# A four-layer graph network: half of layer 2's node blocks carried out in the update stage, the edge features and the carried sums kept in DRAM

## The chip, the cores and the metric

The kernel runs on one core of a Trainium2 chip. The metric is the time on the device in microseconds (us). The core has five engines with an instruction stream each (TensorE or PE, VectorE or DVE, ScalarE or ACT, GpSimd or POOL, SyncE or SP) and 16 DMA engines, on which transfers run that the other engines issue. The engines wait for one another by semaphores that the program sets.

## The reference

There are N = 100000 nodes and E = 25000 edges, sorted by their target `dst`; every feature vector has D = 96 float32 numbers. Four layers follow one another. Each one normalizes the node table, applies relu to it, and adds its result to `x`:

```python
edge_index = jnp.stack([src, dst])
h = relu(layernorm(x)); x = x + L0(h, edge_index)                 # degrees, scatter-add
h = relu(layernorm(x)); x = x + L1(h, edge_index, edge_attr_17)   # node and edge products
h = relu(layernorm(x)); x = x + L2(h, edge_index, edge_attr_4)
h = relu(layernorm(x)); x = x + L3(h, edge_index, edge_attr_96)   # attention over edges
```

The change touches layer 2 above all:

```python
def _mlp(h, W, b, gamma, beta):
    h = relu(h @ W + b)
    mu = mean(h, axis=0); var = mean(square(h - mu), axis=0)
    return gamma * (h - mu) * rsqrt(var + EPS) + beta
node_feat = _mlp(x, W_node, ...)             # over all nodes
edge_feat = _mlp(edge_attr, W_edge, ...)     # over all edges, 4 numbers in each
message = _mlp(concat([x[row], x[col], edge_feat]), W_msg, ...)
return segment_sum(message, col, N) + node_feat
```

Each `_mlp` takes a mean and a variance over all rows, so its product has to be complete before it can be scaled: node and edge product are made in earlier stages, and the message's scaling is known only when all messages have been made.

## The kernel before, in words

**Tiles.** 125 edges make a tile (one on each partition), four tiles a *group* of 500 edges (GE), and there are GR = 50 groups. The node table is cut into NB = 98 *node blocks* of 1024 rows, as [128 partitions x 768] with the rows across, or as [96 x 1024] when turned. The program is a sequence of stages; each is written for each engine apart, as a pipeline over the groups (`pipeline(eng, items, depth, step)`), in which `at` is a step, `at.back(k)` the group of k steps before, and buffers are rings of R = 4 or of 2. `ready`, `landed` and `free` are waits: for a result, for a transfer, and for a buffer's last use.

**Sums over edges with one target.** Inside a tile a matrix product with a matrix of equal targets adds them up. A target can run on from one tile into the next; what a tile takes over from its neighbours is called its *carry*. A short *carry block* behind the message stage and behind the attention stage (`carry_block`) makes for each of the 200 tiles a row of sums that comes from the left, and behind the message stage one from the right too. The class `Totals` then adds it to the edges: `pick_first` (DVE, line 917) multiplies `first_row` and `last_row`, which mark a tile's edges that share its first or last target, with `tile_sel`, which picks one tile out of 100; `place` (PE, line 929) makes the matrix product with the carries; `add` (DVE) adds the result.

**The stages, in order.** *Layer 0*: degrees, then for each group a gather (L513), factors, sums and a scatter-add by GpSimd (L531); in the same steps the product of `edge_attr_4` with W_edge, of which only the statistics are kept (`efs`). *Layer 1*: edges, then a node stage. In the node stage relu of the node product of layer 2 is stored, turned, as `f_table`. *Message stage* (L1575 to L1790): step by step, for one group:

- SP loads the targets as `l_row` (L1582) and `edge_attr_4` as `l_e` (L1585), GpSimd gathers the rows of `src` (L1502);
- DVE normalizes (L1506 to L1520), PE turns the rows (L1683), turns `l_e` (L1689) and multiplies it with W_edge (L1715), ACT applies relu, PE makes the message product (L1702 to L1704), turns it (L1711) and sums it over equal targets (L1722);
- DVE makes the rows on which the sums will be put, `l_base`, and SP stores them as `keep_rows` (L1603), 187.5 KB.

Into the same step two node blocks are woven: SP loads f (L1595, [96 x 1024]) and x (L1598), ACT scales f (L1622), PE turns it by eight transposes in two halves (L1672), DVE adds it to x (L1746), SP stores the block to `out` (L1590). The 98 blocks are done after 49 steps.

*Update stage* ("l2b", L1818 to L1870): SP loads a group's `keep_rows` as `l2b_keep` (L1824), DVE and PE bring the carries (`Totals`), DVE scales the sums, now that the message's mean and variance are known, and adds them to the kept rows (L1870); SP stores the new rows to `keep_rows` (L1829) and GpSimd scatters them into `out` (L1841). *Attention stage* (layer 3), a carry block, and the *final stage* ("l3b"), with `Totals` again and a scatter by GpSimd (`send`, L945).

**Order.** Each engine's order is written out by hand: the position of `turn_rows(...)`, `affine_of(...)` and the edge work in the step sets it. SP issues its transfers in the order of its step on one queue, q1; what GpSimd issues is on q0.

## Time and profile before

| | us |
|---|---|
| median of 3 runs | 3949.3 (3939.67 to 3961.84) |
| profiled execution, its own time | 3961.03 |
| span of its trace | 3959.3 |
| layer-0 stage, 235 to 912 | 677.0 |
| message stage, 2101 to 2787.2 | 686.2 |
| carry block behind it, 2787.2 to 2802.6 | 15.4 |
| update stage, 2802.6 to 3163 | 360.4 |
| attention stage, 3163 to 3625 | 462.0 |
| carry block behind it | 8.8 |
| final stage, 3633.8 to 3959.3 | 325.5 |

The stages stand one behind the other, with a barrier between them, so what one of them gains or loses is gained or lost in the whole. The mean granted TensorE clock of the span is 0.779 of full speed (1.0 is 2.4 GHz, 0.5 is 1.2 GHz). PE is busy 79% of the span, DVE 76%, GpSimd 61%, ACT 40%, and none of these shares says which one sets the pace of a stage.

### The profile page before, as it was taken

How to read it: one execution, taken by the hardware profiler on the slowest of the kernel's cores; microseconds unless marked ns; L12 is line 12 of the kernel's file. 1: busy time of each engine (PE TensorE's matmuls, PEld its weight loads, DVE VectorE, ACT ScalarE, POOL GpSimd, SP SyncE). 2: the span in 40 equal slices, each digit the busy share in tenths (PEclk: the TensorE clock that was granted, in tenths of full speed). 3: DMA queues.
4: the chain of work that ended last, by engine and by line, in shares of the span. 5: the costliest groups of instructions: out<-in, count | busy, mean ns of one | idle time of the engine just before them, and what ended most of it. 6: DMA issues, size and time to landing. Idle time of an engine off the chain costs nothing. (4 is left out here: it accounts for less than half of the span.)

```text
span 3959.3 us, 72294 instructions
## 1 busy us (share of the span) xinstructions
PE 3140.8 (79%) x18155; PEld 2478.0 (63%) x18155; DVE 2997.5 (76%) x11055; ACT 1595.7 (40%) x3321; POOL 2401.9 (61%) x1828
## 2 busy tenths in 40 slices
PE   6668788875997888888885889888899778887554
PEld 1357677663665666656553566566799767777553
DVE  8868888865885999999985676667577578886554
ACT  0012222223443888888873444444000056663000
POOL 3588877877886777753234333332377765553887
PEclk9978888876777999999996777777555578886555
DMA  9546565573333777776656877777233232221221
GB/s 323 151 103 121 115 125 115 115 79 70 78 78 81 217 222 222 225 213 204 206 169 163 218 225 224 220 224 214 64 83 82 70 87 74 75 73 36 58 59 45
DMA packets 588161, 547.10 MB, mean 138 GB/s; under 512 B 431720, under 2 KB 477558, under 8 KB 587251
## 3 DMA queue, kind: packets, MB, share of 16 engines
q1 hardware_dynamic: 377425, 383.32, 35.4%
q0 software_dynamic: 185600, 85.32, 13.0%
q10 hardware_dynamic: 24994, 77.00, 5.5%
q14 instruction: 105, 0.86, 0.1%
q8 instruction: 37, 0.61, 0.1%
HBM read 334.92 MB, written 249.89 MB: 148 GB/s over the span
## 5 line engine op out<-in xcount | busy, mean ns | idle before, releaser
L1502 POOL DMA_INDIRECT l_x<-x_table,l_idx x200 | 246.6, 1233 | 421.9 <-issue 390.7
L531 POOL DMA_INDIRECT x_table<-l_tot,l_to x200 | 404.6, 2023 | 108.3 <-issue 55.8
L1261 POOL DMA_INDIRECT edge_rows<-x_table,dst_i x200 | 242.3, 1211 | 284.9 <-SPq L1233 200.2
L626 PEld LDWEIGHTS l_plook<-deg_h,l_hot 128*125 128x125 f16 x3200 | 313.7, 151 | 87.9 <-issue 87.5
L1841 POOL DMA_INDIRECT out_dram<-edge_rows,end_i x200 | 264.4, 1322 | 151.5 <-issue 141.3
L1502 POOL DMA_INDIRECT l_x<-out_dram,l_idx x200 | 245.7, 1229 | 181.5 <-issue 173.8
L626 PE MATMUL l_plook<-deg_h,l_hot 128*125 128x196 f16 x3200 | 322.9, 268 | 37.9 <-DVE l_sq L751 25.2
L513 POOL DMA_INDIRECT l_x<-in_x_dram,dst_i x200 | 249.5, 1248 | 139.0 <-DMA l_x<-in_x_dram,dst_i 74.9
L945 POOL DMA_INDIRECT out_dram<-l3b_o,l3b_idx x200 | 251.5, 1257 | 116.7 <-DVE l3b_o L2081 61.5
L1337 PE MATMUL n_pt<-ident,n_c 128*96 128x128 f32 x1566 | 209.8, 278 | 126.5 <-ACT n_c L1315 122.3
L1315 ACT ACTIVATE n_c<-n_x,n_shift,n_rstd 128x96 f32<-128x96 f32 (+1 forms) x783 | 290.2, 458 | 10.8 <-DVEq L1412 10.8
L1010 POOL DMA_INDIRECT l_x<-x_table,l_idx x200 | 250.4, 1252 | 69.4 <-issue 51.0
L1248 POOL DMA_INDIRECT agg_table<-edge_rows,end_i x200 | 238.1, 1191 | 78.7 <-issue 75.0
L287 ACT ACTIVATE l_w<-l_w,eps_col 125x8 f32<-125x8 f32 (+1 forms) x150 | 44.1, 294 | 566.5 <-DVE l_w L272 566.3
L929 PE MATMUL l3b_pcar<-carry,l3b_pick 100*125 100x104 f32 x800 | 183.2, 423 | 110.8 <-DVE l3b_pick L917 110.8
L1337 PEld LDWEIGHTS n_pt<-ident,n_c 128*96 128x96 f32 x1566 | 171.1, 129 | 152.7 <-ACT n_c L1315 97.7
L638 PE MATMUL l_ptot<-l_msg,l_same 125*125 125x96 f32 x1000 | 162.0, 334 | 120.2 <-ACT l_msg L584 120.2
L929 PEld LDWEIGHTS l3b_pcar<-carry,l3b_pick 100*125 100x125 f32 x800 | 171.6, 329 | 122.4 <-DVE l3b_pick L917 97.7
L1362 PEld LDWEIGHTS n_pz<-WsT,n_h 97*128 97x128 f32 x1566 | 209.9, 195 | 54.0 <-issue 3.7
L638 PEld LDWEIGHTS l_ptot<-l_msg,l_same 125*125 125x125 f32 x1000 | 153.0, 245 | 128.1 <-ACT l_msg L584 82.8
L1622 ACT ACTIVATE n_fa<-n_ft,node_ac 96x1024 f32<-96x1024 f32 x98 | 121.3, 1238 | 237.3 <-DMA n_ft<-f_table 124.0
L1272 ACT ACTIVATE n_h<-n_pt 96x512 f32<-96x512 f32 (+1 forms) x392 | 208.7, 584 | 19.3 <-PE n_pt L1337 18.5
(290 smaller groups left out, 8635.4 us busy)
## 6 DMA issues: line engine op xcount, KB each, us to landing
n_x<-x_table SPq DMA_DIRECT2D x194, 384.0 KB, 3.2
x_table<-in_x_dram SPq DMA_DIRECT2D x16, 2343.8 KB
n_ag<-agg_table SPq DMA_DIRECT2D x97, 384.0 KB, 4.6
x_table<-n_x SPq DMA_DIRECT2D x97, 384.0 KB
f_table<-n_f ACTq DMA_DIRECT2D x97, 384.0 KB, 4.0
n_ft<-f_table SPq DMA_DIRECT2D x97, 384.0 KB
out_dram<-n_x SPq DMA_DIRECT2D x97, 384.0 KB
agg_table<-zeros ACTq DMA_DIRECT2D x48, 768.0 KB
```

What stands on the lines that cost most here:

```text
L513: pool.indirect_dma_start(X[:, t, :], None, A["x"], bass.IndirectOffsetOnAxis(ap=dst_i[:, t:t + 1], axis=0)).then_inc(s_gat[g % R], 16)
L531: pool.indirect_dma_start(x1, bass.IndirectOffsetOnAxis(ap=to[g % R][:, u:u + 1], axis=0), TOT[g % R][:, u, :], None, compute_op=ALU.add). ...
L626: last = pe.matmul(plook[0:EP, u, k * LH:(k + 1) * LH], H[:, k, j, u * EP:(u + 1) * EP], deg_h[:, s, j, :], start=(j == 0 and s == 0), sto ...
L638: last = pe.matmul(ptot[k][:, i * D:(i + 1) * D], S[k][:, tri(j) + i * EP:tri(j) + (i + 1) * EP], MSG[k][:, j, :], start=(j == i), stop=(j ...
L929: last = pe.matmul(self.pcar[k][:, u * self.w:(u + 1) * self.w], self.pick[k][:, 2 * i + h, u, :], what[:, h, 0:self.w], start=(i == 0 and ...
L945: pool.indirect_dma_start(table, bass.IndirectOffsetOnAxis(ap=idx[at.slot][:, u:u + 1], axis=0), rows[at.slot][:, u, :], None, bounds_chec ...
L1010: pool.indirect_dma_start(X[at.slot][:, u, :], None, x1, bass.IndirectOffsetOnAxis(ap=idx[at.slot][:, u:u + 1], axis=0)).then_inc(s_gat[at ...
L1261: pool.indirect_dma_start(U[:, t, 0:D], None, x2, bass.IndirectOffsetOnAxis(ap=dst_i[:, t:t + 1], axis=0)).then_inc(s_xd, 16)
L1315: last = act.activation(C1[T][0:P, g, :], X[o.slot][0:P, g, :], ACT.Relu, bias=shift[T][0:P, g:g + 1], scale=norm[T].rstd[0:P, g:g + 1])
L1337: last = pe.transpose(p[:, g // 4, (g % 4) * P:(g % 4 + 1) * P], C[at.pair()][0:P, g, :], ident[0:P, 0:P])
L1502: pool.indirect_dma_start(X[at.slot][:, u, :], None, table, bass.IndirectOffsetOnAxis(ap=idx[at.slot][:, u:u + 1], axis=0)).then_inc(s_gat ...
L1841: pool.indirect_dma_start(out, bass.IndirectOffsetOnAxis(ap=end_i[:, t:t + 1], axis=0), U[:, t, 0:D], None, bounds_check=top, oob_is_err=F ...
```

## The change

1. *Layer-0 stage.* `efs`, relu of the product of `edge_attr_4` and W_edge, gets two buffers, and ACT stores it to a new table `ef_table` in DRAM (187.5 KB for a group), one step after it is made.
2. *Message stage.* The load of `edge_attr_4`, its transposes, the product with W_edge and two activations are gone. SP loads `ef_table` instead (`l_ef`, [96 x 500]). Each step has one node block in place of two, blocks 0 to 47 (HN = 48).
3. *Update stage.* The other 50 node blocks are done here, one in each step: two loads and a store by SP, the scaling by ACT, eight transposes by PE, two adds by DVE. GpSimd's scatter waits for `s_blocks` as well, up to a number that it loads from `need_blocks`, so that no edge is written before its node's block is stored.
4. *Carries.* The carry blocks store the carries to `carry_table`, and the first one stores `first_row` and `last_row` as `side_table`. `Totals` (update and final stage) has SP load two rows of each table for a group (one row in the final stage), and `place` is a product with a contraction over these two rows; the picks of DVE and `tile_sel` are gone.

```diff
+    HN = GR // R * R
...
+    ef_table = internal("ef_table", GR * D, GE)
+    side_table = internal("side_table", 2, E)
+    carry_table = [internal(f"carry_table{k}", 2, ET * (D + HEADS)) for k in range(2)]
...
-                            free(act, s_efs, oo, 1)
-                            act.activation(efs[:, :], pef[:, 0:GE], ACT.Relu).then_inc(s_efr, 1)
+                            free(act, s_efs, oo, 2)
+                            if not (oo.fixed and oo.n < 2):
+                                act.wait_ge(s_eft[oo.pair()], 16 * (half_count(oo) - 1))
+                            act.activation(efs[oo.pair()][:, :], pef[:, 0:GE], ACT.Relu).then_inc(s_efr, 1)
...
+                        o = at.back(3)
+                        if is_item(o, GR):
+                            ready(act, s_efr, o)
+                            act.dma_start(ef_group(o), efs[o.pair()][:, :]).then_inc(s_eft[o.pair()], 16)
...
+                    me.done(v.tensor_scalar(need_blocks[:, 1, :], need_blocks[:, 0, :], float(HN), 1.0, ALU.subtract, ALU.max))
...
+                            by_tile_of = side_table.rearrange("w (h t e) -> t w h e", h=2, e=EP)
+                            for k, rows in enumerate((first_row, last_row)):
+                                sp.dma_start(by_tile_of[:, k], rows[:, :, :]).then_inc(s_sd, 16)
                             sp.wait_ge(s_hd, 32)
+                            sp.wait_ge(s_sd, 32)
                         sp.wait_ge(s_t, 32)
+                        rows_of = carry_table[0 if back else 1][:, 0:ET * width].rearrange("w (h t f) -> t w h f", h=2, f=width)
+                        sp.wait_ge(s_e, 1)
+                        sp.dma_start(rows_of[:, 0], carry[:, :, 0:width]).then_inc(s_put, 16)
+                        if back:
+                            sp.wait_ge(s_e, 2)
+                            sp.dma_start(rows_of[:, 1], back.carry[:, :, 0:width]).then_inc(s_put, 16)
+                        sp.wait_ge(s_put, 32 if back else 16)
...
-            def pick_first(self, v, at):
-                free(v, self.s_car, at, 2)
-                shape = [TC, GT, EP]
-                for i, (rows, _) in enumerate(self.sides):
-                    for h in range(2):
-                        last = v.tensor_tensor(self.pick[at.pair()][:, 2 * i + h, :, :], rows[:, h:h + 1, :].to_broadcast(shape),
-                                               tile_sel[:, h, bass.ds(GT * at.n, GT)].rearrange("p (u a) -> p u a", a=1).to_broadcast(shape), ALU.mult)
-                last.then_inc(self.s_pick, 1)
+                self.s_side, self.s_row = ring_sems(f"{tag}_sides_loaded"), ring_sems(f"{tag}_carries_loaded")
+                self.s_car, self.s_used = sem(f"{tag}_carries_placed"), sem(f"{tag}_carries_used")
+
+            def load(self, sp, at):
+                free(sp, self.s_car, at, R)
+                sp_seen(sp)
+                sp.dma_start(self.side[at.slot][0:self.n, :], side_table[0:self.n, bass.ds(GE * at.n, GE)]).then_inc(self.s_side[at.slot], 16)
+                sp.dma_start(self.car[at.slot][0:self.n, :], self.table[0:self.n, bass.ds(GT * self.w * at.n, GT * self.w)]).then_inc(self.s_row[at.slot], 16)
 
             def place(self, pe, at):
                 k = at.pair()
-                ready(pe, self.s_pick, at)
+                landed(pe, self.s_side, at)
+                landed(pe, self.s_row, at)
                 free(pe, self.s_used, at, 2)
-                parts = 2 * len(self.sides)
                 for u in range(GT):
-                    for i, (_, what) in enumerate(self.sides):
-                        for h in range(2):
-                            last = pe.matmul(self.pcar[k][:, u * self.w:(u + 1) * self.w], self.pick[k][:, 2 * i + h, u, :], what[:, h, 0:self.w],
-                                             start=(i == 0 and h == 0), stop=(2 * i + h == parts - 1))
+                    last = pe.matmul(self.pcar[k][:, u * self.w:(u + 1) * self.w], self.side[at.slot][0:self.n, u * EP:(u + 1) * EP],
+                                     self.car[at.slot][0:self.n, u * self.w:(u + 1) * self.w], start=True, stop=True)
                 last.then_inc(self.s_car, 1)
...
-                pair = [At(2 * at.turn + (2 * at.slot + i) // R, (2 * at.slot + i) % R) for i in range(2)]
-                return [b for b in pair if is_item(b, NB)]
+                return [at] if is_item(at, HN) else []
...
-                            free(sp, s_et, at, R)
+                            free(sp, s_r, at, R)
                             sp_seen(sp)
-                            sp.dma_start(E4[at.slot][:, :, 0:4], one_group(e4_groups, at.n)).then_inc(s_e4[at.slot], 16)
+                            sp.dma_start(EF[at.slot][:, :], ef_group(at)).then_inc(s_efl[at.slot], 16)
...
-                            ready(pe, s_efc, o)
+                            landed(pe, s_efl, o)
...
+                        if is_block(at):
+                            b = node_block(at)
+                            P, G = shape(b)
+                            free(sp, s_fa, at, R)
+                            sp_seen(sp)
+                            sp.dma_start(FT[at.slot][:, 0:G, 0:P], f_block(b, P, G)).then_inc(s_ft[at.slot], 16)
+                            left(sp, s_on, at)
+                            sp_seen(sp)
+                            sp.dma_start(XN[at.slot][0:P, 0:G, :].rearrange("p g f -> p (g f)"), one_block(x2, b)).then_inc(s_xn[at.slot], 16)
+                        if is_item(at, GR):
+                            tot.load(sp, at)
...
+                        o = at.back(2)
+                        if is_block(o):
+                            b = node_block(o)
+                            P, G = shape(b)
+                            sp.wait_ge(s_o, 2 * o.n + 2)
+                            sp_seen(sp)
+                            sp.dma_start(one_block(out, b), XN[o.slot][0:P, 0:G, :].rearrange("p g f -> p (g f)")).then_inc(s_on[o.slot], 16)
+                        o = at.back(3)
+                        if is_block(o):
+                            landed(sp, s_on, o)
+                            sp_seen(sp)
+                            sp.sem_inc(s_blocks, 1)
+                    pipeline(sp, GR, 3, step)
...
+                        t = GT * g + GT - 1
+                        blocks_kept = pool.value_load(need_blocks[0:1, 1, t:t + 1], min_val=1, max_val=NB - HN)
+                        pool.wait_ge(s_blocks, blocks_kept)
+                        seen(pool)
...
+                            act.activation(FA[at.pair()][:, 0:G, 0:P], FT[at.slot][:, 0:G, 0:P], ACT.Identity,
+                                           bias=node_ac[:, 1:2], scale=node_ac[:, 0:1]).then_inc(s_fa, 1)
...
+                    def turn_rows(at, h):
+                        if is_block(at):
+                            P, G = shape(node_block(at))
+                            g0, n = halves(G)[h]
+                            ready(pe, s_fa, at)
+                            if not (at.fixed and at.n == 0):
+                                pe.wait_ge(s_o, 2 * at.n + h - 1)
+                            for g in range(n):
+                                last = pe.transpose(pO[h][0:P, g * D:(g + 1) * D], FA[at.pair()][:, g0 + g, 0:P], ident[0:D, 0:D])
+                            last.then_inc(s_ot, 1)
+
                     def step(at):
                         if is_item(at, GR):
                             tot.place(pe, at)
-                    pipeline(pe, GR, 0, step)
+                        for h in range(2):
+                            turn_rows(at.back(1), h)
+                    pipeline(pe, GR, 1, step)
...
-                    def step(at):
-                        if is_item(at, GR):
-                            tot.pick_first(v, at)
+                    def add_rows(at, h):
+                        if is_block(at):
+                            P, G = shape(node_block(at))
+                            g0, n = halves(G)[h]
+                            v.wait_ge(s_ot, 2 * at.n + h + 1)
+                            if h == 0:
+                                landed(v, s_xn, at)
+                            x = XN[at.slot][0:P, g0:g0 + n, :]
+                            v.tensor_tensor(x, pO[h][0:P, 0:n * D].rearrange("p (g f) -> p g f", g=n), x, ALU.add).then_inc(s_o, 1)
+
+                    def step(at):
+                        for h in range(2):
+                            add_rows(at.back(1), h)
```

On SP's queue, in the message stage, one step of before stands like this (row load, `edge_attr_4`, a store and two loads for each of two blocks, the kept rows):

```order
L1582 DMA l_row<-in_dst_dram 125x500
L1585 DMA l_e<-in_edge_attr_dram 125x4x4
L1590 DMA out_dram<-n_x 128x768 x2
L1595 DMA n_ft<-f_table 96x1024
L1598 DMA n_x<-x_table 128x768
L1595 DMA n_ft<-f_table 96x1024
L1598 DMA n_x<-x_table 128x768
```

and one step of the change:

```order
L1590 DMA l_row<-in_dst_dram 125x500
L1593 DMA l_ef<-ef_table 96x500
L1598 DMA out_dram<-n_x 128x768
L1603 DMA n_ft<-f_table 96x1024
L1606 DMA n_x<-x_table 128x768
```

with the store of the kept rows behind them in both. Three block transfers and the small load are gone, and a load of 187.5 KB has come.

On SP's queue in the update stage of before, three loads of kept rows go ahead, and then each step is a store and a load:

```order
L1824 DMA l2b_keep<-keep_rows 125x4x96 x3
L1829 DMA keep_rows<-edge_rows 125x4x96
L1824 DMA l2b_keep<-keep_rows 125x4x96
L1829 DMA keep_rows<-edge_rows 125x4x96
L1824 DMA l2b_keep<-keep_rows 125x4x96
```

and one step of the change is this (`n2b_ft` and `n2b_x` are the block's two tables, the row with `out_dram` stores the block of two steps before):

```order
L1830 DMA n2b_ft<-f_table 96x1024
L1833 DMA n2b_x<-x_table 128x768
L942 DMA l2b_side<-side_table 2x500
L943 DMA l2b_car<-carry_table 2x388
L1838 DMA l2b_keep<-keep_rows 125x4x96
L1843 DMA keep_rows<-edge_rows 125x4x96
L1850 DMA out_dram<-n2b_x 128x768
```

Two transfers of a step have become seven. On PE, in the message stage, most of one step of before (`n_po` are the transposes of node blocks, `l_pe` the work on `edge_attr_4`):

```order
L1672 MATMUL n_po<-ident,n_fa 128x96 x4
L1683 MATMUL l_pt<-ident,l_c 96x125 x8
L1689 MATMUL l_pe<-ident,l_e 5x125 x4
L1672 MATMUL n_po<-ident,n_fa 128x96 x4
L1698 MATMUL l_pf<-Wnode,l_ht 125x96 x4
L1702 MATMUL l_pr<-l_ht,Wmsg 96x500
L1703 MATMUL l_pr<-l_ht,Wmsg 96x500
L1704 MATMUL l_pr<-l_ef,Wc 96x500
L1672 MATMUL n_po<-ident,n_fa 128x96 x4
L1711 MATMUL l_pn<-ident,l_rt 125x96 x4
L1715 MATMUL l_pe<-l_e4t,Wedge 96x500
L1672 MATMUL n_po<-ident,n_fa 128x96 x4
```

and the whole step of the change:

```order
L1673 MATMUL n_po<-ident,n_fa 128x96 x4
L1684 MATMUL l_pt<-ident,l_c 96x125 x8
L1673 MATMUL n_po<-ident,n_fa 128x96 x4
L1693 MATMUL l_pf<-Wnode,l_ht 125x96 x4
L1697 MATMUL l_pr<-l_ht,Wmsg 96x500
L1698 MATMUL l_pr<-l_ht,Wmsg 96x500
L1699 MATMUL l_pr<-l_ef,Wc 96x500
L1706 MATMUL l_pn<-ident,l_rt 125x96 x4
L1714 MATMUL l_pu<-l_rn,l_same 125x97 x4
```

Eight of 16 block transposes, four transposes of `l_e` and a product are gone; the rest stands in the order of before.

## Rows read from the trace of the kernel before

**Rows 1.** Windows, by stage (us; busy and count by engine; PEclk; DMA share; GB/s).
```profile
2101.00:2787.20 686.20, 585.58 (x2783) 399.06 (x2783) 462.38 (x1355) 304.08 (x448) 246.59 (x200) 0.75 0.77 215
2802.60:3163.00 360.40, 336.32 (x1600) 336.07 (x1600) 254.11 (x551) 0.00 (x0) 264.44 (x200) 0.50 0.34 78
```

**Rows 2.** Window of 48 steps of the message stage, line L1490 alone (DVE).
```profile
2122.70:2751.80 629.10, 7.46 (x48) 0.75 0.79 222
```

**Rows 3.** Waits of SP, 2120 to 2680: us in total, times, longest.
```profile
SPq L243 <- DMA out_dram<-n_x: 57.6, 40, 2.3
SPq L243 <- DVE n_x L1746: 27.8, 22, 4.3
```

**Rows 4.** Instructions of line L1585, 2200 to 2700: ns min/median/max.
```profile
L1585 SPq DMA_DIRECT2D l_e<-in_edge_attr_dram x37: 1779/2732/3766, 2205.1 to 2691.0; - x37
```

**Rows 5.** DVE's lines, 2120 to 2680: busy us, mean ns; idle before.
```profile
L1746 DVE TENSOR_TENSOR n_x<-n_po,n_x 128x384 f32<-128x384 f32 x167 | 91.6, 549 | 25.5 <-PE n_po L1672 19.1 <-DVE l_c L1520 5.9
...
L319 DVE TENSOR_TENSOR l_same<-l_row,dst_f 125x500 f32<-125x500 int32 x42 | 28.5, 680 | 76.0 <-DMA l_row<-in_dst_dram 68.9 <-PE l_pu L1722 7.1
...
L292 DVE RECIPROCAL l_rstd<-l_w 125x8 f32<-125x8 f32 x43 | 8.7, 203 | 59.8 <-ACT l_w L287 59.8
```

**Rows 6.** Windows of three steps of the message stage (columns as in rows 1).
```profile
2196.03:2209.41 13.38, 9.17 (x57) 5.91 (x56) 9.26 (x29) 6.24 (x10) 4.97 (x4) 0.99 0.84 223
2398.46:2414.29 15.83, 15.70 (x52) 9.75 (x53) 9.40 (x29) 5.16 (x9) 4.94 (x4) 0.50 0.76 225
2414.29:2426.11 11.82, 11.27 (x61) 8.67 (x61) 9.06 (x29) 6.90 (x10) 4.84 (x4) 0.79 0.75 212
```

**Rows 7.** DMA queues, 3710.98:3713.54 and 2903.50:2908.63: packets, MB, share of 16 engines.
```profile
q1 hardware_dynamic: 505, 0.19, 30.1%
...
q1 hardware_dynamic: 1009, 0.38, 30.2%
```

**Rows 8.** DMA queues, 3252.15:3254.34.
```profile
q1 hardware_dynamic: 147, 0.26, 31.3%
```

**Rows 9.** Window in the message stage with the highest DMA share.
```profile
2429.00:2435.00 6.00, 5.71 (x28) 3.22 (x28) 4.24 (x19) 3.32 (x6) 3.49 (x3) 1.00 0.97 258
```

**Rows 10.** Instructions of line L1870: ns min/median/max, first and last start.
```profile
L1870 DVE TENSOR_TENSOR edge_rows<-l2b_keep,l2b_w x50: 557/557/559, 2814.4 to 3143.7; 125x384 f32 x40, 125x384 f32<-125x384 f32 x10
```

**Rows 11.** DMA queues and issues, 2850 to 3140.
```profile
q1 hardware_dynamic: 43246, 16.44, 23.3%
q0 software_dynamic: 10702, 7.29, 12.0%
...
out_dram<-edge_rows,end_i POOLq DMA_INDIRECT x169
```

**Rows 12.** GpSimd's lines, 3633 to 3960.
```profile
L945 POOL DMA_INDIRECT out_dram<-l3b_o,l3b_idx x200 | 251.5, 1257 | 116.7 <-DVE l3b_o L2081 61.5 <-issue 54.8 <-DMA out_dram<-l3b_o,l3b_idx 0.3
```

**Rows 13.** Lines by form, 300 to 850 (layer-0 stage).
```profile
L531 POOL DMA_INDIRECT x_table<-l_tot,l_to x161 | 326.6, 2028 | 84.2 <-issue 44.7 <-DMA x_table<-l_tot,l_to 39.5
...
L584 ACT ACTIVATE l_msg<-l_x,l_fac 125x96 f32 x160 | 61.6, 455 | 209.1 <-DVE l_fac L805 209.1
```

**Rows 14.** DMA queues and issues, 2200 to 2700.
```profile
q0 software_dynamic: 9472, 7.28, 7.3%
...
l_row<-in_dst_dram SPq DMA_DIRECT2D x37, 244.1 KB
```

**Rows 15.** PE's lines by form in a step at clock 0.50, 2399.70 to 2415.89.
```profile
L1672 PE MATMUL n_po<-ident,n_fa 96*128 96x96 f32 x16 | 3.5, 373 | 0.0
...
L1715 PE MATMUL l_pe<-l_e4t,Wedge 5*96 5x500 f32 x2 | 2.0, 1090 | 0.0
...
L1689 PE MATMUL l_pe<-ident,l_e 125*5 125x125 f32 x4 | 1.0, 406 | 0.0
```

**Rows 16.** The page's DMA issues: count, KB, us from issue to landing.
```profile
n_x<-x_table SPq DMA_DIRECT2D x194, 384.0 KB, 3.2
```

**Rows 17.** Instructions of line L945: ns min/median/max.
```profile
L945 POOL DMA_INDIRECT out_dram<-l3b_o,l3b_idx x200: 1185/1190/1694, 3642.2 to 3953.2; - x100
```

More of the change, by code:

```diff
@@ L384, in build @@
             e4T = sb("e4T", [5, GE], c=c)
-            efs = sb("efs", [D, GE], c=c)
+            efs = [sb(f"efs{k}", [D, GE], c=c) for k in range(2)]
             plook = pb("l0_plook", [NP, GT, 512], c)
@@ L587, in step @@
                             clear(2 * at.n, min(2, FULL - 2 * at.n) if at.fixed else 2)
-                    pipeline(act, GR, 2, step)
+                        o = at.back(3)
+                        if is_item(o, GR):
+                            ready(act, s_efr, o)
+                            act.dma_start(ef_group(o), efs[o.pair()][:, :]).then_inc(s_eft[o.pair()], 16)
+                    pipeline(act, GR, 3, step)
+                    for k in range(2):
+                        act.wait_ge(s_eft[k], 16 * (GR // 2))
                 @block.tensor
@@ L905, in __init__ @@
             def __init__(self, tag, c, width, back=None):
-                self.w = width
-                self.sides = [(first_row, carry)] + ([(last_row, back.carry)] if back else [])
-                self.pick = [sb(f"{tag}_pick{k}", [TC, 2 * len(self.sides), GT, EP], c=c) for k in range(2)]
+                self.w, self.n, self.table = width, 2 if back else 1, carry_table[0 if back else 1]
+                self.side = [sb(f"{tag}_side{k}", [2, GE], c=c) for k in range(R)]
+                self.car = [sb(f"{tag}_car{k}", [2, GT * width], c=c) for k in range(R)]
@@ L1660, in _ @@
                 def _(pe):
-                    pe.wait_ge(s_one, R + 3)
+                    pe.wait_ge(s_one, 3)
                     def turn_rows(at, i, h):
@@ L1684, in step @@
                             last.then_inc(s_t, 1)
-                        if is_item(at, GR):
-                            landed(pe, s_e4, at)
-                            free(pe, s_efc, at, 1)
-                            for u in range(GT):
-                                last = pe.transpose(pE[0:5, u * EP:(u + 1) * EP], E4[at.slot][:, u, :], ident[0:EP, 0:EP])
-                            last.then_inc(s_et, 1)
                         turn_rows(at.back(1), 0, 1)
@@ L1728, in _ @@
                     me = Steps(v, s_vs)
-                    for k in range(R):
-                        v.memset(E4[k][:, :, 4:5], 1.0).then_inc(s_one, 1)
                     for k in range(2):
@@ L1816, in build, with node_block, is_block @@
             s_kept = ring_sems("l2b_kept")
+            FT = [sb(f"n2b_ft{k}", [D, NG, NP], c=c) for k in range(R)]
+            FA = [sb(f"n2b_fa{k}", [D, NG, NP], c=c) for k in range(2)]
+            XN = [sb(f"n2b_x{k}", [NP, NG, D], c=c) for k in range(R)]
+            pO = [pb(f"n2b_po{h}", [NP, 512], c) for h in range(2)]
+            s_ft, s_xn, s_on = ring_sems("n2b_f_loaded"), ring_sems("n2b_x_loaded"), ring_sems("n2b_stored")
+            s_fa, s_ot, s_o, s_blocks = sem("n2b_affine_ready"), sem("n2b_turned"), sem("n2b_o_ready"), sem("n2b_blocks_kept")
+            def node_block(at):
+                return at.back(-HN)
+            def is_block(at):
+                return not at.fixed or 0 <= at.n < NB - HN
             with nc.Block() as block:
@@ L1843, in _ @@
                     pool.wait_ge(s_put, 16 * ET)
+                @block.scalar
+                def _(act):
+                    def step(at):
+                        if is_block(at):
+                            P, G = shape(node_block(at))
+                            landed(act, s_ft, at)
+                            if not (at.fixed and at.n < 2):
+                                act.wait_ge(s_ot, 2 * at.n - 2)
+                            act.activation(FA[at.pair()][:, 0:G, 0:P], FT[at.slot][:, 0:G, 0:P], ACT.Identity,
+                                           bias=node_ac[:, 1:2], scale=node_ac[:, 0:1]).then_inc(s_fa, 1)
+                    pipeline(act, NB - HN, 0, step)
                 @block.tensor
                 def _(pe):
+                    def turn_rows(at, h):
[8 more added lines that the diff above has]
+                            last.then_inc(s_ot, 1)
                     def step(at):
@@ L2044, in _, with step @@
                 def _(sp):
-                    load_kept(sp, KP, s_o, s_kp)
+                    def step(at):
+                        if is_item(at, GR):
+                            tot.load(sp, at)
+                            free(sp, s_o, at, R)
+                            sp_seen(sp)
+                            sp.dma_start(KP[at.slot][:, :, :], one_group(keep_groups, at.n)).then_inc(s_kp[at.slot], 16)
+                    pipeline(sp, GR, 0, step)
                 @block.gpsimd
```

58 lines of the change are left out of this document (18 added, 40 removed).

## Prediction

> **What bounds the kernel now.** I read the busy times by stage first. The message stage takes 686.2 us and the update stage 360.4 [rows 1]. The change touches these two above all, and beside them the layer-0 stage, the final stage and the two short carry blocks.
>
> *Message stage.* 48 of its 50 steps take 629.1 us [rows 2], so 13.11 us each, and 686.2 − 50 × 13.11 = 30.7 us are start and drain. No engine fills it: PE is busy 586 us of 686, DVE 462. What fills it is the DMA queue that SP feeds. In 560 us SP waits for a semaphore only 85 us (57.6 + 27.8) [rows 3]; the rest it spends in issuing, where the small `edge_attr_4` load alone sits 2.7 us in the queue's door [rows 4]. DVE waits on its transfers too, 68.9 us for `l_row` [rows 5].
>
> Three steps show how PE's clock comes into it [rows 6]. At a granted clock of 0.99 a step takes 13.38 us with PE busy 9.17, so DMA sets it. At 0.50 (1.2 GHz, half rate) it takes 15.83 with PE busy 15.70, so PE sets it, and the step behind it takes 11.82, because the transfers got ahead meanwhile. The stage's mean clock is 0.75, but a step is held by PE only when it lies at half rate as a whole.
>
> *Which engines the transfers use.* One load of `keep_rows` (125 partitions, 187.5 KB) with nothing of SP's beside it has SP's queue at 30.1% of 16 engines for 2.56 us, and two that lie one behind the other have it at 30.2% for 5.13 us [rows 7]. So such a transfer has five engines' worth, and two take twice the time instead of ten engines: they share the same five. An `l_row` load, also of 125 partitions, has 31.3% for 2.19 us [rows 8]. Block transfers (96 or 128 partitions, 384 KB) bring the share to 0.97 [rows 9]. So a step's DMA time is decided on the five engines that have a part of everything.
>
> *Update stage.* The step is 329.3 / 49 = 6.72 us [rows 10] and PE sets it: busy 336 of 360 us at clock 0.50 [rows 1], on the 32 `l2b_pcar` records of a group (1600 / 50). SP's queue has 23.3% of 16 engines there [rows 11], which is 0.233 × 16 / 5 = 75% of those five.
>
> *Final and layer-0 stage.* GpSimd sets both: 200 scatters of 1257 ns with 54.8 / 180 = 0.3 us between them [rows 12] are some 306 us of the final stage; in the layer-0 stage its adds run 326.6 us of 550, with 84.2 us of gaps before them [rows 13], and its gathers between them.
>
> **The change part by part.**
>
> *Message stage, DMA.* What a step spends on the five engines: keep store 2.56 us, `l_row` 2.19, gathers 0.073 × 500 / 37 = 0.99 [rows 14]. Of 13.11 us 7.37 are left for two blocks and the `edge_attr_4` load. That load has 500 packets like the keep load's but of 16 bytes, so 0 to half of 2.56 us; I take 0.6, nearer the low end, as its bytes are 4% of the keep's. A block (load f, load x, store out) is then 3.4 us, between 3.05 and 3.7. The new load of 187.5 KB over 96 partitions is a sixth of a block's bytes: 0.57. With one block, a step after the change is 2.56 + 2.19 + 0.99 + 3.4 + 0.57 = 9.7 us by DMA (9.3 to 10.05).
>
> *Message stage, engines.* DVE is busy 9.26 us in a step [rows 6] and loses two adds of 0.549 [rows 5]: 8.2, plus at most the 59.8 / 43 = 1.4 us in which it waits for ACT's square root, so up to 9.6. ACT loses a copy, a relu and an affine and was never full. PE at half rate loses the edge product, its four transposes and eight of 16 block transposes, 2.0 + 1.0 + 3.5 / 2 = 4.75 us [rows 15]: 15.83 − 4.75 = 11.1 us, still over the DMA's 9.7. If one step in six lies at half rate as a whole, the mean rises by 0.2; with DVE and DMA within 0.2 of each other I add 0.3 more: 10.2 us. The stage becomes 50 × 10.2 + 30.7 = 541, **−145 us** (−190 at 9.3, −100 at 11.1).
>
> *Update stage.* PE's 32 records become 8 with a contraction over two rows, plus eight transposes. DVE loses four picks and gets two adds of 0.55 [rows 5]. Neither binds any more, and GpSimd's four scatters need 4 × (1.26 + 0.3) = 6.2 us by the final stage's row [rows 12] and run at 6.72 a step today; its added register load stands in the 3 us of slack that this leaves. But SP now issues a block beside both keep transfers, and all have a part on the same five engines: 5.13 + 3.4 + scatters 0.120 × 290 × 4 / 169 = 0.82 [rows 11], and 0.05 for the two small loads of two rows (no row shows such a load; 0 to 0.2, since they move 7 KB), 9.4 us. The ends are 9.0 (block at 3.05) and 10.5 (a block at the 258 GB/s of the full window [rows 9]: 1.18 MB / 258 = 4.57). SP runs two steps ahead of DVE, so the queue does not run dry while it waits for the store of three steps before; I add nothing for that. Start and end were 360.4 − 329.3 = 31.1 us; the start gets some 2 us shorter (no picks, no 32 records ahead of the first add) and GpSimd, which ended late behind DVE, now has slack in every step but must wait for the last block's store: I take 26. Sum 49 × 9.4 + 26 = 487, **+126 us** (+106 to +180).
>
> The Trainium skill (DMA: Bandwidth & Descriptors, "Why a DMA increments its semaphore by 16 and not by 1") says that a transfer issued from SP or ACT runs on the largest number of engines up to 16 that divides the slowest dimension of both sides, and on the lowest-numbered ones: 5 for 125 partitions, 16 for 96 or 128. By that rule the three transfers of a block queue behind both keep transfers on engines 0 to 4, and the sum is the 9.4 above. The trace agrees with its 30%.
>
> *Carry blocks.* The block behind the message stage now stores both carries and waits for them, where DVE now goes on at once. A store's landing is not among the rows; 384 KB loads take 3.2 us [rows 16], and a small store should be at that or under it. I take 3 us (2 to 4.6, the upper end being a whole block at the full window's rate); the same once more behind the attention stage: **+6 us**. The stores of the sides go out beside the tails' wait, at nothing; without that cover some 3 us.
>
> *Final stage.* DVE's picks and half of PE's work go, GpSimd stays the bound. A scatter's mean is 1257 ns, its median 1190 [rows 12, 17], so at best 200 × 0.067 = 13 us come back if DVE's work is what stretches some of them; **−5 us** (0 to −13).
>
> *Layer-0 stage.* ACT, idle most of the time, issues 50 stores of 187.5 KB, 0.57 us of DMA in 13.5. GpSimd waits 39.5 us for its own adds to land [rows 13]; those may take longer, **+3 us** (0 to +10). ACT's wait for the store of two groups before is covered by its waits for DVE's factors (209 us) [rows 13]; without them some 3 us a step. The removed fills at the program's start, and DVE's extra `need_blocks` step, are under 1 us.
>
> Sum: −145 + 126 + 6 − 5 + 3 = **−15 us**. The profiled execution took 3961.0 us, 0.3% above the median of 3949.3, so 3946 against it and **3934 us** against the median.
>
> **The rivals.**
>
> 1. *Slower: PE stays at half rate in the message stage.* With a quarter of its work gone PE pauses more. If each step takes the 11.1 us of half rate, the stage gains only 100 us and the sum is +30: 3979. For it: the update stage sits at 0.50 with PE busy 93% of the time [rows 1]. Against it: today's stage also has steps at 0.99, with PE idle 4 of 13 us. It decides from a step of 10.5 us on. The Trainium skill (TensorE: Matmul & The Clock Gate, "HAM oscillation — how this bites in real kernels") tells of PE falling back to the low clock after pauses; the trace's 0.50 steps have hardly any. 0.20.
> 2. *Slower: the update stage pays the full window's price.* 10.5 us a step: +54 more, 3988. For it: under load the blocks did go at 258 GB/s; against it: the message stage's own balance gives at most 3.7 a block. 0.12.
> 3. *Faster: keep transfers and blocks don't meet on the same engines.* Spread evenly, 5.13 × 0.302 + 3.4 + 0.82 = 5.8 us, so GpSimd would set the update step at today's 6.7: 49 × 2.7 = 132 us less than forecast, 3802. Against it: the two back-to-back transfers at 30%. 0.06.
> 4. *Faster: DMA at its cheap end.* 9.3 and 9.0 us: −45 and −20, 3869. 0.15.
>
> The forecast has 0.47.
>
> **How the numbers follow.** A measurement of this kernel tells some 0.5% (20 us) from no change. Faster than 3929.6: rivals 3 and 4 and somewhat under half of the forecast, 0.42. Within 20 us: half of the forecast and the mild end of rival 1, 0.29. Slower: 0.29. The range from 3866 to 3998 takes in rivals 1, 2 and 4 and leaves out rival 3 and what lies beyond the others, less than 0.2; the forecast's own range is 3909 to 3959.
>
> **What would show it.** Message stage: steps of 9.7 to 10.5 us with SP still hardly waiting; rival 1 shows as steps at 0.50 throughout. Update stage: DMA share near (0.30 × 5.13 + 3.4 + 0.82) / 9.4 = 0.6, steps of 9.4 us, GpSimd waiting for DVE's rows or for SP, DVE and PE idle. Steps under 7.5 us there would refute the five shared engines. Carry blocks 3 us longer each, final stage within 13 us of now. The prediction is wrong if the message stage gains under 110 or the update stage loses over 170 or under 90.

## The result, and the profile after

The changed kernel takes 3832.0 us (median of 4 runs, 3818.6 to 3844.7) against 3949.1 before: a ratio of 0.970, with an interval of 0.966 to 0.974. It is 117 us faster where 15 were forecast, and its time lies outside the range. The profiled execution took 3844.7 us, 116.3 less than the one of before, so the two traces hold the whole difference.

Windows of the changed kernel by stage: layer-0 stage, message stage, carry block, update stage, final stage from its first scatter (columns as in [rows 1]):

```profile
236.00:929.00 693.00, 539.81 (x4106) 463.65 (x4106) 552.15 (x2659) 150.96 (x374) 534.22 (x305) 0.80 0.65 119
...
2118.20:2596.90 478.70, 362.85 (x2089) 253.05 (x2088) 409.08 (x1253) 197.32 (x298) 253.98 (x200) 0.90 0.72 205
...
2596.90:2615.00 18.10, 4.99 (x24) 4.09 (x24) 2.64 (x7) 1.38 (x4) 0.00 (x0) 0.54 0.18 29
2615.00:3055.70 440.70, 171.79 (x799) 149.56 (x799) 185.49 (x451) 61.69 (x50) 239.11 (x200) 0.50 0.70 197
...
3535.50:3843.00 307.50, 95.72 (x385) 83.98 (x384) 113.73 (x294) 0.00 (x0) 241.92 (x200) 0.50 0.25 59
```

| | before | after | difference | forecast |
|---|---|---|---|---|
| message stage | 686.2 | 478.7 | -207.5 | -145 |
| update stage | 360.4 | 440.7 | +80.3 | +126 |
| first carry block | 15.4 | 18.1 | +2.7 | +3 |
| final stage, first scatter to end | 317.1 | 307.5 | -9.6 | -5 |
| layer-0 stage, first to last add | 673.1 | 691.7 | +18.6 | +3 |

So the forecast had every sign right, and erred by 62 us in the message stage and by 46 in the update stage, both to the same side. (The last row is explained with the experiments: this stage varies as much between executions.)

The message step, from a window between two starts of the same instruction as in [rows 2], and the update step, from the instructions that end it as in [rows 10]:

```profile
2141.10:2567.00 425.90, 7.75 (x48) 0.92 0.76 218
```

```profile
L1935 DVE TENSOR_TENSOR edge_rows<-l2b_keep,l2b_w x50: 557/557/559, 2632.2 to 3037.5; 125x384 f32 x40, 125x384 f32<-125x384 f32 x10
```

The x48 counts instructions. The window of [rows 2] runs from the start of the first of them to the start of the last:

```profile
2122.67 0.17 DVE L1490 COPY l_idx<-src_i 125x4 int32<-125x4 int32 x1
...
2751.75 0.16 DVE L1490 COPY l_idx<-src_i 125x4 int32<-125x4 int32 x1
```

So it holds 47 steps, not 48, and so do all windows of this kind here. The step of before is 629.1 / 47 = 13.38 us, not the 13.11 of the prediction (13.1 in the expectations below); a step of the changed kernel is 425.9 / 47 = 9.06 us (10.2 forecast). An update step is (3037.5 - 2632.2) / 49 = 8.27 us (6.72 before, 9.4 forecast). The mean granted clock of the message stage's steps rose to 0.92; in [rows 2] it is 0.75.

What an update step does to the DMA engines is seen in one of them: the view of the transfers over 8.4 us of the changed kernel's update stage (2706 to 2714.4). The first line is the busy share of the 16 engines in 40 slices, in tenths, the second what they moved:

```profile
DMA  2332333333333335769999947595686999989998
GB/s 101 102 112 85 90 95 99 86 90 101 88 110 84 95 97 128 150 146 316 368 372 364 348 118 206 168 226 157 220 293 278 440 303 293 234 210 273 273 303 208
...
q1 hardware_dynamic: 1383, 1.52, 62.3%
```

Five of 16 engines are 0.31. For more than a third of the step the digit is 2 or 3 at about 95 GB/s, near the 30% that a load of kept rows alone has in [rows 7]. The view doesn't name the engines; read with those rows, five work off the kept rows there while eleven have nothing to do. The digit never falls under 2.

### The profile page after: what moved, and what is told of

It reads as the page before. It is cut to its first block and busy times, and to the rows that moved or that the text cites. A ratio compares the mean times of both kernels' runs of the same rounds, so it can differ in the third digit from the quotient of the medians.

```text
span 3843.0 us, 68774 instructions
## 1 busy us (share of the span) xinstructions
PE 2679.5 (70%) x16255; PEld 2067.9 (54%) x16255; DVE 2821.0 (73%) x10751; ACT 1552.5 (40%) x3221; POOL 2373.4 (62%) x1826
## 3 DMA queue, kind: packets, MB, share of 16 engines
q0 software_dynamic: 185600, 85.32, 13.1%
## 5 line engine op out<-in xcount | busy, mean ns | idle before, releaser
L1871 POOL DMA_INDIRECT out_dram<-edge_rows,end_i x200 | 239.1, 1196 | 246.1 <-issue 156.1
L639 PEld LDWEIGHTS l_plook<-deg_h,l_hot 128*125 128x125 f16 x3200 | 322.0, 154 | 96.9 <-issue 96.6
L639 PE MATMUL l_plook<-deg_h,l_hot 128*125 128x196 f16 x3200 | 331.0, 272 | 45.3 <-DVE l_sq L764 31.1
L967 POOL DMA_INDIRECT out_dram<-l3b_o,l3b_idx x200 | 241.9, 1210 | 117.6 <-issue 112.7
L951 PE MATMUL l2b_pcar<-l2b_car,l2b_side 2*125 2x97 f32 x400 | 98.3, 422 | 246.9 <-DMA l2b_car<-carry_table 245.7
L951 PEld LDWEIGHTS l2b_pcar<-l2b_car,l2b_side 2*125 2x125 f32 x400 | 87.5, 321 | 260.2 <-DMA l2b_side<-side_table 204.0
L1919 DVE TENSOR_TENSOR n2b_x<-n2b_po,n2b_x 128x384 f32<-128x384 f32 (+1 forms) x100 | 55.1, 556 | 234.1 <-PE n2b_po L1897 231.7
L951 PE MATMUL l3b_pcar<-l3b_car,l3b_side 1*125 1x104 f32 x400 | 99.5, 425 | 178.9 <-DVE l3b_t L958 168.6
```

The costliest lines, as they stand in the source:

```text
L639: last = pe.matmul(plook[0:EP, u, k * LH:(k + 1) * LH], H[:, k, j, u * EP:(u + 1) * EP], deg_h[:, s, j, :], start=(j == 0 and s == 0), sto ...
L951: last = pe.matmul(self.pcar[k][:, u * self.w:(u + 1) * self.w], self.side[at.slot][0:self.n, u * EP:(u + 1) * EP], self.car[at.slot][0:se ...
L967: pool.indirect_dma_start(table, bass.IndirectOffsetOnAxis(ap=idx[at.slot][:, u:u + 1], axis=0), rows[at.slot][:, u, :], None, bounds_chec ...
L1871: pool.indirect_dma_start(out, bass.IndirectOffsetOnAxis(ap=end_i[:, t:t + 1], axis=0), U[:, t, 0:D], None, bounds_check=top, oob_is_err=F ...
```

## The experiments

Two theories stood against each other. **A:** transfers of 125 partitions all use the same five DMA engines; these are full in the message stage of both kernels and in the update stage of the changed one, and their work sets the steps. **B:** the load of all 16 engines, or a loop of waits between SP, DMA, ACT, PE and DVE, sets them. Times are of the whole kernel; medians of before were 3955.8 to 3959.0 us in these comparisons.

**1. Transfers that use all engines** (`a1_split`). In the changed kernel, in both stages, for the kept rows and for the message stage's load of targets (one of the transfers is shown):

```diff
+        WIDE = EP // 16 * 16
+        def in_two(eng, to, of, sem):
+            for a, b in ((0, WIDE), (WIDE, EP)):
+                eng.dma_start(to[a:b], of[a:b]).then_inc(sem, 16)
...
-                            sp.dma_start(KP[at.slot][:, :, :], one_group(keep_groups, at.n)).then_inc(s_kp[at.slot], 16)
+                            in_two(sp, KP[at.slot][:, :, :], one_group(keep_groups, at.n), s_kp[at.slot])
-                            landed(v, s_kp, o)
+                            landed(v, s_kp, o, 32)
```

> The changed kernel with every transfer of kept rows (message and update stage) and the message stage's load of targets issued as two transfers, of 112 and of 13 partitions. Theory A, five shared engines: a transfer of 125 partitions loads five DMA engines, one of 112 loads all 16. The update step then falls from 8.3 us to GpSimd's 6.2 to 6.7 (-80 to -105 us) and the message step from 9.0 to 8.2 to 8.5, where DVE is full (-25 to -40): 3690 to 3730 us in all. Theory B, the steps are set by the load of all 16 engines or by the loop of waits between SP and DVE: both steps stay within 0.3 us of now, the whole within 20 us of 3832.

Measured: 3762.6 us, ratio to before 0.952 (0.949 to 0.955); 69 us under the changed kernel, and slower than the 3690 to 3730 expected. Its message window, the instructions that end an update step, and 8 us of the update stage's transfers:

```profile
2117.70:2517.00 399.30, 7.74 (x48) 0.98 0.88 233
```

```profile
L1941 DVE TENSOR_TENSOR edge_rows<-l2b_keep,l2b_w x50: 557/557/559, 2579.5 to 2944.8; 125x384 f32 x40, 125x384 f32<-125x384 f32 x10
```

```profile
DMA  9997549688998969899999997721000343899713
```

The message step is 399.3 / 47 = 8.50 us, where DVE has hardly anything left to wait for (busy 355 of 380 us, with some 11 us of waits). The update step is 365.3 / 49 = 7.46. The long stretches of 3 are gone, and some slices are empty: the five engines no longer bind. In the message stage the step came down to DVE's, as A said, though only by 0.56 us; in the update stage it fell by 0.8 us, not by the 1.6 to 2.1 expected, so a second limit stands close behind the first. Run 4 finds it.

**2. A second load of the kept rows** (`e1_keep2`) **and of f** (`e2_ft2`), into buffers that nothing reads, in the changed kernel's update stage:

```diff
                             sp.dma_start(KP[at.slot][:, :, :], one_group(keep_groups, at.n)).then_inc(s_kp[at.slot], 16)
+                            sp.dma_start(KP2[at.slot][:, :, :], one_group(keep_groups, at.n)).then_inc(s_kp[at.slot], 16)
```

> The changed kernel with each load of kept rows in the update stage issued a second time, into a buffer that nothing reads. Theory A, five engines that are never idle there set the step: it grows from 8.44 us by a whole further transfer on five engines, 2.2 to 2.5 us, to 10.6 to 10.9. Theory B, the loop of waits between SP and DVE sets it: under 1 us more, as the load goes out beside others. The price also tells whether 2.56 us, taken from a transfer alone, was too much.

> The changed kernel with each block's load of f in the update stage issued a second time (384 KB over 96 partitions). A third of a block's transfers: by the prediction's 3.4 us a block the step grows by 1.13 us to 9.6; if a block costs less where everything is queued, by 0.8 to 1.0.

The update steps of the one and of the other:

```profile
L1937 DVE TENSOR_TENSOR edge_rows<-l2b_keep,l2b_w x50: 557/557/559, 2621.4 to 3112.7; 125x384 f32 x40, 125x384 f32<-125x384 f32 x10
```

```profile
L1937 DVE TENSOR_TENSOR edge_rows<-l2b_keep,l2b_w x50: 557/557/559, 2611.7 to 3088.6; 125x384 f32 x40, 125x384 f32<-125x384 f32 x10
```

491.3 / 49 = 10.03 and 476.9 / 49 = 9.73 us (one execution each, 3925.5 and 3903.8 us). So in this busy queue one more load of kept rows adds 10.03 - 8.27 = **1.76 us** to the step, and one more load of f 9.73 - 8.27 = **1.46 us**. The first is over B's 1 us, under A's 2.2, and well under the 2.56 that the same load takes alone [rows 7]; the second is over the 1.13 that a third of the forecast's block would be. Both expectations missed the size: in a busy step kept rows add less than they take alone, and blocks more than forecast.

The packets themselves are not quicker under load. In the traces the 384-byte packets on q1 take 24.1 ns in the mean in the final stage of before (3645 to 3950), where the loads go alone, and 25.0 ns in the changed update stage (2650 to 3020). So part of an added load's time lies beside other packets or in gaps that the step had left. The five engines are then not shown to be the only limit of this step; SP also waits for DVE in it, 114.8 of 390 us (2640 to 3030):

```profile
SPq L247 <- DVE edge_rows L1935: 114.8, 46, 3.3
```

**3. The edge features apart.** In the kernel before alone (`b2_ef`), and taken out of the changed one (`d1_noef`):

```diff
-                            sp.dma_start(E4[at.slot][:, :, 0:4], one_group(e4_groups, at.n)).then_inc(s_e4[at.slot], 16)
+                            sp.dma_start(EF[at.slot][:, :], ef_group(at)).then_inc(s_e4[at.slot], 16)
...
-                            pe.matmul(pE[:, 0:GE], Wedge[:, :], E4T[:, :], start=True, stop=True).then_inc(s_ef, 1)
```

> The kernel before with the edge features alone: stored in the layer-0 stage, loaded in the message stage, two node blocks a step as before. By the prediction's terms (small load 0.6 us of DMA, new load 0.57) the message step stays at 13.1 us, and the layer-0 stage costs the 20 us seen: 3955 to 3970 us. Rival, the small load is dear (2 us, as its 500 packets are as many as those of the kept rows): the step falls to 11.7 us, -68 us: about 3900 us.

> The changed kernel without the edge-feature part: edge_attr_4 loaded, turned and multiplied in the message stage as before, one node block a step, nothing stored in the layer-0 stage. By the prediction's terms the message step stays at 9.0 to 9.3 us and the layer-0 stage gives back 20 us: 3810 to 3830 us. Rival, the small load costs 2 us: step 10.5, +70 us, 3880 us.

Measured: 3961.6 us, ratio 1.001 (0.999 to 1.003), and 3840.3, ratio 0.971 (0.967 to 0.974), which is no different from the changed kernel's. Message windows of 47 steps, of the one and of the other:

```profile
2121.55:2730.95 609.40, 7.47 (x48) 0.74 0.82 241
```

```profile
2131.00:2559.00 428.00, 7.72 (x48) 0.97 0.71 198
```

609.4 / 47 = 12.97 and 428.0 / 47 = 9.11 us. With one block the new load replaces the small one at almost the same price (9.06 against 9.11), and in the whole this part of the change shows no gain in either kernel; `d1_noef` was expected at 3810 to 3830 us. With two blocks the step fell from 13.38 to 12.97 us, some 20 us in the stage, but in an execution that was the fastest of ten and 17 us under their median.

The runs also give the price of a block, since between two message stages with the same edge features only the second block differs: 13.38 - 9.11 = **4.27 us** with the old ones and 12.97 - 9.06 = **3.91 us** with the new. That is what the step loses, and not a transfer's time alone. With one block DVE is busy 8.1 of 9.06 us, so DMA by itself might have gone lower. And with two, PE sets some steps: of the 47 steps of before eight lie wholly at the clock of 0.50 and take 15.2 us in the mean, the others 13.0, so some 0.4 us of the 13.38 may be PE's and have gone with the clock's rise.

**4. Another order** (`f2_order`, `f1_best`). In the update stage PE turns the block first and then places the next group's carries, and SP loads sides and carries ahead of the block; once on the changed kernel, once on that of run 1:

```diff
-                        if is_item(at, GR):
-                            tot.place(pe, at)
                         for h in range(2):
                             turn_rows(at.back(1), h)
+                        if is_item(at, GR):
+                            tot.place(pe, at)
```

> The changed kernel with that order on PE and SP alone, transfers of 125 partitions as they are. Theory A: the five engines stay full, so the step stays at 8.3 to 8.5 us and the whole at 3832. Theory B: the loop sets the step already, which falls by some 0.6 us, 30 us in all.

> The changed kernel with the transfers in 112 and 13 partitions, and in the update stage PE turning the block before it places the carries, with SP's loads of sides and carries ahead of the block's. Where the five engines no longer bind, a loop of 3 steps through SP, DMA, ACT, PE and DVE does (22.8 us); PE's wait for the next group's carries, 2 us of it, goes: the update step falls from 7.6 to about 6.9 us, the whole from 3762 to some 3730. If DMA as a whole (share 0.84) binds, nothing: within 10 us of 3762.

Measured: 3831.4 us with transfers of 125 partitions, no change against 3832; 3711.9 with the divided ones, 51 us under run 1, ratio to before 0.937 (0.933 to 0.940). The update steps of the first, and the scatters and the window of the second:

```profile
L1936 DVE TENSOR_TENSOR edge_rows<-l2b_keep,l2b_w x50: 557/557/559, 2607.0 to 3017.6; 125x384 f32 x40, 125x384 f32<-125x384 f32 x10
```

```profile
L1878 POOL DMA_INDIRECT out_dram<-edge_rows,end_i x200: 1185/1189/1547, 2603.2 to 2931.1; - x100
```

```profile
2603.20:2931.10 327.90, 162.55 (x743) 138.97 (x743) 173.55 (x423) 57.80 (x47) 242.36 (x200) 0.50 0.94 251
```

The same edit gives nothing with undivided transfers (410.6 / 49 = 8.38 us) and much with divided ones: four scatters take 4 × 327.9 / 199 = 6.59 us, which is GpSimd's own pace, at a DMA share of 0.94. That pair separates the theories: the loop of waits (B) is real, but stood behind A. This is the fastest version that was run, 120 us under the changed kernel.

**5. The divided transfers elsewhere.** In the kernel before (`b4_split`), and in the fastest version's final stage as well (`g1_final`), where a load goes alone:

> The kernel before with nothing changed but that the message stage's stores of kept rows and loads of targets go out as two transfers, of 112 and of 13 partitions. Theory A, five full engines set today's step of 13.1 us: it falls by some 2.4 us (1.2 for each of the two) to 10.7 to 11.5, where DVE with its waits and PE's half-rate steps stand: -80 to -115 us, 3840 to 3880. Theory B, the load of all 16 engines sets it (share 0.79): within 0.5 us of 13.1.

> The fastest version so far (112 and 13 partitions, changed order in the update stage) with the final stage's loads of kept rows cut in the same two. GpSimd sets that stage, so the whole stays within 10 us of 3712. What it is for: a load with nothing of SP's beside it. Theory A: the large part has nearly all 16 engines and is over in 0.8 to 1.2 us, where the whole transfer had 30% of them for 2.56. Theory B: 30% as before.

Measured: 3888.1 us, ratio 0.984 (0.979 to 0.989), and 3716.8, as expected no different from 3711.9. The message window of the first, and the queue of SP while one load of the final stage ran in the second:

```profile
2114.05:2684.45 570.40, 7.49 (x48) 0.81 0.87 244
```

```profile
q1 hardware_dynamic: 530, 0.19, 69.9%
```

The message step of before falls from 13.38 to 570.4 / 47 = 12.14 us, less than expected by A and more than by B (and 3888 us is over the 3840 to 3880 expected by A). What holds it there is not shown. The load of all 16 engines is near its fullest, 244 GB/s against 258 [rows 9], but from 2120 to 2670 SP also waited 124.7 of 550 us for DVE's blocks, and PE was busy 498 of the window's 570 us. The load of the second run, both parts of it, is over in 1.14 us (3496.76 to 3497.90), with the queue at 69.9%, where it took 2.56 at 30.1% [rows 7]. The Trainium skill (DMA: Bandwidth & Descriptors, "Why a DMA increments its semaphore by 16 and not by 1") has a rule that gives 16 engines to a transfer of 112 partitions and five to one of 125; the shares of 69.9% and 30.1% agree with it.

**6. The carries apart** (`b3_tot`), on the kernel before: loads of two rows in place of the picks.

> The kernel before with the carries part alone: sides and carries stored by the carry blocks, two rows of each loaded for a group, four products instead of 16, no picks. By the prediction's terms: carry blocks +6 us, final stage -5, and the update step falls from PE's 6.72 us to GpSimd's 6.2 to 6.5 (-10 to -25): 3930 to 3945 us beside some 3956. Rival: the small loads, for which PE waits in the changed kernel, set the update step: no gain or a loss there.

Measured: 3932.6 us, ratio 0.993 (0.991 to 0.996). Its scatters in the update stage:

```profile
L1852 POOL DMA_INDIRECT out_dram<-edge_rows,end_i x200: 1185/1195/1572, 2822.2 to 3145.8; - x100
```

4 × 323.6 / 199 = 6.50 us, GpSimd's pace in place of PE's 6.72. The rival fell: where no blocks stand in the queue, the small loads are in time.

**7. The layer-0 stores cut** (`c1_eftiny`). The message stage loads the first group's features each time, so those of the other groups are left out:

```diff
-                            act.dma_start(ef_group(o), efs[o.pair()][:, :]).then_inc(s_eft[o.pair()], 16)
+                            p = D if o.fixed and o.n == 0 else 1
+                            act.dma_start(ef_group(o)[0:p], efs[o.pair()][0:p, :]).then_inc(s_eft[o.pair()], 16)
```

> The changed kernel with the layer-0 stores cut to one partition (2 KB instead of 187.5) from the second group on, and the message stage loading the first group's features each time (so the edge features of the other groups are left out). If the bytes of the stores delay GpSimd's adds, the layer-0 stage goes back from 693 to about 674 us, 3812 us in all. If ACT's issuing and its new waits do it, the stage stays at 690 or more and the whole at 3832.

Measured: 3829.1 us, no change. Its adds ran from 234.1 to 904.2, 670.1 us. The adds of before and of the changed kernel, between which the table has 18.6 us:

```profile
L531 POOL DMA_INDIRECT x_table<-l_tot,l_to x200: 1970/1992/2469, 235.1 to 908.2; - x100
...
L536 POOL DMA_INDIRECT x_table<-l_tot,l_to x200: 1971/1993/2486, 236.3 to 928.0; - x100
```

That does not show the bytes to be the cause, since the full stores stand in `a1_split` and `b2_ef` as well, and there the adds of the stage are these:

```profile
L542 POOL DMA_INDIRECT x_table<-l_tot,l_to x200: 1970/1996/2384, 235.4 to 906.4; - x100
```

```profile
L536 POOL DMA_INDIRECT x_table<-l_tot,l_to x200: 1971/1993/2303, 234.6 to 908.5; - x100
```

That is 671.0 and 673.9 us, and without any store 680.9 in `d1_noef` (235.6 to 916.5). With the full stores alone the stage varies from 671 to 692 us between executions; the 18.6 us of the table are no effect of the change that could be told from that.

## Why the prediction was wrong

**What held.** Five engines that serve all transfers of 125 partitions are a bound: dividing these transfers took 1.2 us from the message step of before, 0.6 from that of the changed kernel and 0.8 from its update step (runs 1 and 5). PE doesn't bind the update stage any more. The swap of the small load for the new one costs next to nothing (0.6 against 0.57 in the sum; 9.11 against 9.06 us in run 3). Carry block +2.7 and final stage -9.6 us lie in their bounds.

Rival 1 is refuted: the clock rose instead of staying at half rate. Rival 2 was right about the block, whose price of 3.9 to 4.3 us is near its 4.57, and wrong about the step, 8.27 us against 10.5, since it kept 2.56 for each transfer of kept rows. Rival 3's time was near the measured one, but its update step of 6.7 us was not, and runs 1, 2 and 4 speak against its mechanism. Rival 4 had the right direction, and still was too dear: 9.3 and 9.0 us against 9.06 and 8.27. One of the forecast's own signs of being wrong came true: the update stage lost 80 us, under 90.

**The step that failed** is the first of the change part, "Message stage, DMA": it took 2.56 us for a transfer of kept rows and 2.19 for a load of targets from transfers that ran *alone*, subtracted them from the full step, and gave the rest to the blocks, 3.4 us each. In a busy step one more load of kept rows adds 1.76 us, and a block 3.9 to 4.3. (The load of targets was not measured in this way.) One wrong price thus entered twice, with opposite signs, and both times on the slow side:

- message stage: one block less is -3.9 to -4.3 us a step, not -3.4, which is 25 to 44 us of the 62 missed;
- update stage: 2 × 1.76 + 3.9 + 0.82 + 0.05 = 8.3 us, or 8.7 with 4.3 for the block, in place of 5.13 + 3.4 + 0.82 + 0.05 = 9.4. Measured were 8.27, so the step alone made 55 us; start and end, taken at 26 us, came to 440.7 - 405.3 = 35.4, which gave 9 back and leaves the 46 missed.

The prices from the two stages agree: three times the added load of f, an estimate for a block in the update stage, is 4.4 us.

**The second step**: "I add 0.3 more" and 0.2 for half-rate steps, together 0.5 us a step or 25 us, for DVE and PE. The clock was 0.92, and the step stood at 9.06 us, under the 9.7 that the sum had for DMA alone and 0.56 over the 8.50 at which DVE stops it in run 1.

**A slip in the count** is the smaller part: the window of [rows 2] holds 47 steps, so that a step was 13.38 us and start and drain were 17 us, not 30.7. With that and the same terms the block would be 3.5 us, the step 10.3 and the stage some 534 us instead of 541. Measured start and drain were 478.7 - 50 × 9.06 = 25.7.

The forecast of a wait was wrong too: SP did wait in the message stage, and for DVE's block, 87.8 of 420 us (2140 to 2560; one wait of 18.6 among them), where in 560 us of before it waited 27.8 for that block and 57.6 for a transfer [rows 3]:

```profile
SPq L247 <- DVE n_x L1736: 87.8, 42, 18.6
```

So the changed message step is not DMA's alone: DVE is busy 381 of its 426 us, and the five engines cost what divided transfers give back.

By parts, the edge features gave nothing that could be told (run 3) and the carries some 25 us (run 6), so that, by subtraction, about 90 of the 117 us come from moving half of the blocks; no run has that part alone. The move pays since a message step loses the whole of a block's price, while an update step, in which DMA had room under PE's 6.72 us, grows by only 1.55.

## What to carry to other kernels

Take a transfer's price from a stage with a busy queue, by the difference of two such stages or by doubling it there. For kept rows the price of a transfer that runs alone was 45% too high here, and subtracting it from a full step made everything else too cheap. Look at the DMA row in a window of a single step: here a floor of 3 that lasted went with transfers that five of 16 engines serve, and cutting 125 partitions into 112 and 13 took 69 us from this kernel. Between the starts of 48 instructions lie 47 steps. An order that shortens a loop of waits is worth trying again after the limit in front of it has been removed: here it gave 0 us before that and 51 after.

## What was not expected of the hardware

The clock has two levels, 1.2 and 2.4 GHz, and 0.75 is a mean of the two. With less work for PE the mean granted clock of the message stage's steps went up, from 0.75 (PE busy 487 of 560 us) to 0.92 (331 of 420), and to 0.97 in `d1_noef` (387 of 428), where PE still does the edge product. In `b2_ef`, with less PE work (480 of 609) but steps of 12.97 us, it stayed at 0.74, and in `b4_split`, with all of it (498 of 570) and steps of 12.14, it was 0.81. The kernels with the shorter steps had the higher clock; why was not tried.
